# Expert blocks of 128 rows, four to a slot, in four groups of batches, with scatters and zeroed tails spread over the steps

### What does this kernel compute?

```python
x = layernorm(x + attention(x))              # x: (16, 512, 256)
probs = softmax(x.reshape(-1, 256) @ gate_w.T)      # 32 experts
top_w, top_idx = top_k(probs, 8); top_w /= sum(top_w)
comb = sum over k of one_hot(top_idx) * top_w
for guw, dw, w_e in experts:                 # gate/up 256 -> 2*128, down 128 -> 256
    g, u = split(x @ guw.T)
    out += (u * silu(g)) @ dw.T * w_e
x = layernorm(x + out)
```

### What was edited?

Blocks have 128 rows in place of 256, and a slot is four of them, taken as two pairs: a pair is moved in by two transfers, transposed into one bank, copied once, and moved out by two transfers. Gate and up take 48 matmuls of 128 columns a slot in place of 24 of 256; down and the transposes keep their number. The groups are 5, 5, 4 and 2 batches, with 48, 48, 40 and 24 slots, 160 in all; the sums of the first group begin beside slot 52 (84 before) and the last group has 64 gathers (96 before). There is a fourth table, ScalarE's tanh takes four pieces a slot in place of two, and VectorE keeps a quarter of the row copies after the sums have begun. Scatters, eight at a time before, are put at single steps over 26 steps, and the zeroed tails, 32 at once before, go out one a step.

```diff
-BLK = 256
-GROUPS = ((0, 8), (8, 13), (13, 16))
+BLK = P
+SB = 4
+GROUPS = ((0, 5), (5, 10), (10, 14), (14, 16))
 NG = len(GROUPS)
 GMAX = max(hi - lo for lo, hi in GROUPS)
 RS = [(hi - lo) * T + BLK for lo, hi in GROUPS]
 NDUMMY = 32
 NROW = [E * rs + NDUMMY * BLK for rs in RS]
 MB = GMAX * T // BLK
-NSLOT = [((hi - lo) * T * TOPK // BLK + E) // 2 for lo, hi in GROUPS]
+NSLOT = [((hi - lo) * T * TOPK // BLK + E) // SB for lo, hi in GROUPS]
 SLOT0 = [sum(NSLOT[:g]) for g in range(NG + 1)]
 S = SLOT0[-1]
 LAG = 2
 TWO_Y = STEPS
-COMBINE = ((SLOT0[1] + 4, SLOT0[2] + 2), (SLOT0[2] + 4, SLOT0[3] + 2), (SLOT0[3] + 4, SLOT0[3] + 16))
+COMBINE = [(SLOT0[g + 1] + 4, SLOT0[g + 2] + 2) for g in range(NG - 1)] + [(S + 4, S + 12)]
 NK = COMBINE[-1][1]
 NXR = 4
 NYG = 12
...
-TPARTS = [-(-2 * n // P) for n in NSLOT]
+TPARTS = [-(-SB * n // P) for n in NSLOT]
...
+SCATTER_STEPS = 26
+
+
+def scatter_plan():
+
+    at = {}
+    for b in range(B):
+        for n in range(NT * TOPK):
+            step = (b + 1) * STEPS + SLOT_RANK + 1 + n * SCATTER_STEPS // (NT * TOPK)
+            at.setdefault(divmod(step, STEPS), []).append((b, n))
+    return at
+
+
+SCATTER_AT = scatter_plan()
...
-    return n % 2 == 1 and n // 2 + LAG < COMBINE[0][0]
+    return n % 2 == 1 and (n // 2 % 2 == 0 or n // 2 + LAG < COMBINE[0][0])
...
-        xT = pT[0][:, :, :].rearrange("p h t -> p (h t)").bitcast(F16).rearrange("p (r k t) -> p r k t", r=NXR, k=2 * NC)
+        xT = pT[0][:, :, :].rearrange("p h t -> p (h t)").bitcast(F16).rearrange("p (r j k t) -> p r j k t", r=NXR, j=2, k=2 * NC)
...
-            def clear_tails(g):
-
-                wait(sp, s_tab, g + 1)
-                for e in range(E):
-                    if e % NREG == 0:
-                        sp.load(tail_regs, ztab[0:1, g, e:e + NREG])
-                    row = sp.snap(tail_regs[e % NREG], min_val=0, max_val=NROW[g] - BLK)
-                    sp.dma_start(xsort[g][bass.ds(row, BLK), :].rearrange("(a b) c -> a (b c)", a=16),
-                                 zeros_h.rearrange("(a b) c -> a (b c)", a=16)).then_inc(s_tail, 16)
-
-            def block_in(n):
-
-                if n >= 2 * S:
+            def clear_tail(g, e):
+
+                if e == 0:
+                    wait(sp, s_tab, g + 1)
+                if e % NREG == 0:
+                    sp.load(tail_regs, ztab[0:1, g, e:e + NREG])
+                row = sp.snap(tail_regs[e % NREG], min_val=0, max_val=NROW[g] - BLK)
+                sp.dma_start(xsort[g][bass.ds(row, BLK), :].rearrange("(a b) c -> a (b c)", a=16),
+                             zeros_h.rearrange("(a b) c -> a (b c)", a=16)).then_inc(s_tail, 16)
+
+            def pair_in(p):
+
+                if p >= 2 * S:
                     return
-                g = GROUP_OF[n // 2]
-                if n == 2 * SLOT0[g]:
-                    wait(sp, s_scat, 512 * GROUPS[g][1])
-                    wait(sp, s_tail, 16 * (NG + E * (g + 1)))
-                if n == 0:
-                    wait(sp, s_st, 64 * NB)
-                wait(sp, s_xt, n - NXR + 1)
-                src = xsort[g][bass.ds(x_row(n), BLK), :].rearrange("(p m) c -> p m c", m=2)
-                sp.dma_start(xnat[:, n % NXR, :, :], src).then_inc(s_xs[n % NXR], 16)
-
-            def block_out(n):
-
-                wait(sp, s_yc[n % 2], n // 2 + 1)
-                dst = ysort[GROUP_OF[n // 2]][bass.ds(y_row(n), BLK), :].rearrange("(p m) c -> p m c", m=2)
-                sp.dma_start(dst, ysb[:, n % 2, :, :].bitcast(I32)).then_inc(s_ys[n % 2], 16)
+                r = p % NXR
+                for j in range(2):
+                    n = 2 * p + j
+                    g = GROUP_OF[n // SB]
+                    if n == SB * SLOT0[g]:
+                        wait(sp, s_scat, 512 * GROUPS[g][1])
+                        wait(sp, s_tail, 16 * (NG + E * (g + 1)))
+                    if n == 0:
+                        wait(sp, s_st, 64 * NB)
+                    if j == 0:
+                        wait(sp, s_xt, p - NXR + 1)
+                    sp.dma_start(xnat[:, r, j, :], xsort[g][bass.ds(x_row(n), BLK), :]).then_inc(s_xs[r], 16)
+
+            def pair_out(p):
+
+                wait(sp, s_yc[p % 2], p // 2 + 1)
+                for j in range(2):
+                    n = 2 * p + j
+                    sp.dma_start(ysort[GROUP_OF[n // SB]][bass.ds(y_row(n), BLK), :],
+                                 ysb[:, p % 2, j, :].bitcast(I32)).then_inc(s_ys[p % 2], 16)
 
             def sum_rows(q):
 
...
-                if e == SLOT_TAILS:
-                    for g in table_of(i - 1):
-                        clear_tails(g)
+                at = i * STEPS + e
+                for g, (lo, hi) in enumerate(GROUPS):
+                    if 0 <= at - (hi + 1) * STEPS - SLOT_TAILS < E:
+                        clear_tail(g, at - (hi + 1) * STEPS - SLOT_TAILS)
 
...
@@ -622,8 +643,8 @@
                     if i > 0:
                         end_of_batch(i, e)
                     tails(i, e)
-            for n in range(6):
-                block_in(n)
+            for p in range(NXR):
+                pair_in(p)
             for k in range(NK):
                 i, e = NB + k // STEPS, k % STEPS
                 if i == NB:
@@ -631,9 +652,9 @@
                 tails(i, e)
                 for a in range(2):
                     if k < S:
-                        block_in(2 * k + 6 + a)
+                        pair_in(2 * k + NXR + a)
                     if 0 <= k - LAG < S:
-                        block_out(2 * (k - LAG) + a)
+                        pair_out(2 * (k - LAG) + a)
                 for n in UNITS_AT.get(k - 1, ()):
...
-            def scatter(b, t):
-
-                g = batch_group(b)
-                if t == 0:
+            def at_step(i, e):
+
+                if i < NB:
+                    wait(pool, s_st, 64 * i + 2 * e)
+                else:
+                    wait(pool, s_g, (i - NB) * STEPS + e - 1)
+
+            def scatter(b, n):
+
+                g, t, k = batch_group(b), n // TOPK, n % TOPK
+                if n == 0:
                     wait(pool, s_idx, b + 1)
                     wait(pool, s_lo, b + 1)
-                for k in range(TOPK):
-                    at = idx[:, b, t * TOPK + k:t * TOPK + k + 1]
-                    pool.indirect_dma_start(xsort[g][:, :], bass.IndirectOffsetOnAxis(ap=at, axis=0),
-                                            xhl[:, t, :], None).then_inc(s_scat, 16)
+                at = idx[:, b, n:n + 1]
+                pool.indirect_dma_start(xsort[g][:, :], bass.IndirectOffsetOnAxis(ap=at, axis=0),
+                                        xhl[:, t, :], None).then_inc(s_scat, 16)
 
             def gather(n):
 
...
+                        wait(pool, s_ys[r], 32 * SLOT0[g + 1])
                 wait(pool, s_use, n - NYG + 1)
                 at = idx[:, b, t * TOPK + k:t * TOPK + k + 1]
...
-                    if e == 0 and i >= 2:
-                        scatter(i - 2, 1)
                     if e == 2 and i + 2 < NB:
                         load_x(i + 2)
-                    if e in (5, 10) and i >= 2:
-                        scatter(i - 2, (5, 10).index(e) + 2)
                     if e == SLOT_NORM[0] and has(i, 1, NB):
                         rsqrt(i - 1)
                     if e == SLOT_NORM[2] and has(i, 1, NB):
                         store_x1(i - 1)
-                    if e == 29 and has(i, 1, NB):
-                        scatter(i - 1, 0)
+                    for b, n in SCATTER_AT.get((i, e), ()):
+                        at_step(i, e)
+                        scatter(b, n)
             for n in range(B * NT * TOPK):
                 gather(n)
...
-            def block_turn(n):
-
-                if n >= 2 * S:
+            def pair_turn(p):
+
+                if p >= 2 * S:
                     return
-                k, r = BANK_X[n % 2], n % NXR
-                wait(pe, s_xs[r], 16 * (n // NXR + 1))
-                if n < 2:
+                k, r = BANK_X[p % 2], p % NXR
+                wait(pe, s_xs[r], 32 * (p // NXR + 1))
+                if p < 2:
                     wait(pe, *odd.last[k])
-                wait(pe, s_xe, n - 1)
+                wait(pe, s_xe, p - 1)
                 o = ps[:, k, :].bitcast(F16)
-                for c in range(2 * NC):
-                    for m in range(2):
-                        last = nc.tensor.transpose(o[:, c * BLK + m * P:c * BLK + (m + 1) * P],
-                                                   xnat[:, r, m, c * P:(c + 1) * P], identh[:, :])
+                for j in range(2):
+                    for c in range(2 * NC):
+                        at = (2 * NC * j + c) * P
+                        last = nc.tensor.transpose(o[:, at:at + P], xnat[:, r, j, c * P:(c + 1) * P], identh[:, :])
                 last.then_inc(s_xt, 1)
 
...
-                for a in range(2):
-                    n = 2 * s + a
-                    e, r = expert(n), n % NXR
```

(93 more changed lines are left out.)

### Where does the old version spend its time?

How to read it: one execution, slowest core, us unless ns; L and a number is a source line. 1 busy time by engine, 2 the same in 40 slices (tenths; PEclk the granted TensorE clock), 3 DMA queues, 4 the chain that set the end, 5 groups by cost and what they waited for, 6 DMA issues and landing times.

```text
span 2705.9 us, 54861 instructions
## 1 busy us (share of the span) xinstructions
PE 2032.3 (75%) x17262; PEld 1440.4 (53%) x17262; DVE 1731.2 (64%) x3701; ACT 1413.0 (52%) x2741; POOL 1154.4 (43%) x1220
## 2 busy tenths in 40 slices
PE   3887787778877577777758898699987878888600
PEld 2444444444444244444434787599976666777500
DVE  3767666676766467677645556355577777777644
ACT  1555554455544245444425666477766666777500
POOL 0005225423542333455315403100077777777777
PEclk8889888988889799999879899799999988999855
DMA  4445556455635745565464756866688888899743
GB/s 138 126 150 169 156 171 204 149 165 184 199 117 174 250 131 169 171 189 173 137 231 158 231 196 220 276 219 219 219 283 276 270 266 272 283 291 298 236 117 110
DMA packets 320531, 540.96 MB, mean 200 GB/s; under 512 B 45745, under 2 KB 166865, under 8 KB 318673
## 3 DMA queue, kind: packets, MB, share of 16 engines
q1 hardware_dynamic: 240960, 357.81, 41.6%
q0 software_dynamic: 53760, 151.06, 17.7%
q10 hardware_dynamic: 25536, 28.58, 3.4%
HBM read 292.71 MB, written 269.75 MB: 208 GB/s over the span
## 4 chain that ended last, share of the span: by engine, by line
PE 41%; DVE 21%; DMA 13%; issue 10%; ACT 6%; POOL 6%; SPq 3%; ACTq 1%; DVEq 0%; POOLq 0%
DMA ks<-y_sorted,idx 9%; PE ps L863 5%; POOL ks L693 4%; PE ps L804 4%; PE ps L829 4%; PE ps L851 3%; DVE mn L1391 3%; DVE qs L1583 3%; PE ps L936 3%; PE ps L917 2%; PE ps L919 2%; PE ps L918 2%; PE ps L876 2%; PE ps L815 2%; SPq L549 2%
## 5 line engine op out<-in xcount | busy, mean ns | idle before, releaser
L1063 ACT ACTIVATE pT<-ps 128x1024 f16<-128x1024 f16 (+4 forms) x1376 | 780.3, 587 | 521.4 <-PE ps L853 407.4
L679 POOL DMA_INDIRECT x_sorted<-xhl,idx x512 | 537.9, 1051 | 371.8 <-DVE idx L1446 220.6
L693 POOL DMA_INDIRECT ks<-y_sorted,idx x512 | 514.6, 1005 | 414.0 <-DMA y_sorted<-work 255.2
L1391 DVE TENSOR_REDUCE mn<-ps 128x1 f32<-128x512 f32 (+3 forms) x704 | 424.1, 634 | 137.4 <-PE ps L831 133.1
L917 PE MATMUL ps<-pT,gu_hi 128*128 128x256 f16 x1408 | 391.9, 278 | 106.6 <-ACT pT L1063 102.5
L829 PE MATMUL ps<-ks,qs 96*128 96x512 bf16 (+3 forms) x1024 | 316.0, 342 | 143.5 <-DVE mn L1391 74.4
L918 PE MATMUL ps<-pT,gu_hi 128*128 128x256 f16 x1408 | 391.2, 278 | 0.0
L919 PE MATMUL ps<-pT,gu_lo 128*128 128x256 f16 x1408 | 390.9, 278 | 0.0
L851 PE MATMUL ps<-qs,ks 99*128 99x512 bf16 (+3 forms) x1024 | 314.0, 328 | 0.0
L1583 DVE SCALAR_TENSOR_TENSOR qs<-ks,w,qs 128x256 f32<-128x256 f32 x448 | 216.7, 484 | 138.4 <-DMA ks<-y_sorted,idx 117.6
L863 PE MATMUL ps<-pT,vx 128*32 128x512 f32 (+3 forms) x2048 | 213.3, 492 | 75.9 <-ACT pT L1063 75.7
(11 more groups left out here) (172 smaller groups left out, 3572.6 us busy)
## 6 DMA issues: line engine op xcount, KB each, us to landing
qs<-x_sorted SPq DMA_DIRECT2D x352, 256.0 KB
y_sorted<-work SPq DMA_DIRECT2D x352, 256.0 KB
x_sorted<-zeros_h SPq DMA_DIRECT2D x99, 256.0 KB
qk_parts<-pbuf SPq DMA_DIRECT2D x64, 384.0 KB, 3.6
qs<-qk_parts SPq DMA_DIRECT2D x64, 384.0 KB, 4.3
ks<-qk_parts SPq DMA_DIRECT2D x64, 384.0 KB, 6.1
qk_parts<-pbuf SPq DMA_DIRECT2D x64, 256.0 KB, 3.6
attention<-yev ACTq DMA_DIRECT2D x64, 256.0 KB
```

The costliest lines, as they stand in the source:

```text
L679: pool.indirect_dma_start(xsort[g][:, :], bass.IndirectOffsetOnAxis(ap=at, axis=0), xhl[:, t, :], None).then_inc(s_scat, 16)
L693: pool.indirect_dma_start(yg[:, n % NYG, :].bitcast(I32), None, ysort[g][:, :], bass.IndirectOffsetOnAxis(ap=at, axis=0)).then_inc(s_yg[n ...
L1063: return nc.scalar.activation(o, i, f, **k)
L1391: V.tensor_reduce(mn[:, tt, h0:h0 + nh], ps[:, odd_bank("max", at, m), 0:nh * n].rearrange("p (a n) -> p a n", a=nh), axis=AX.X, op=ALU.ma ...
```

### What were the times without the change?

| | before |
|---|---|
| median of the timed runs | 2721.12 us |
| profiled execution: time, span | 2707.73 us, 2705.9 us |
| PE busy | 2032.3 us (75%) |
| PE weight load busy | 1440.4 us (53%) |
| VectorE busy | 1731.2 us (64%) |
| ScalarE busy | 1413.0 us (52%) |
| GpSimd busy | 1154.4 us (43%) |
| mean DMA rate | 200 GB/s |

### Faster or slower?

Run time went up by 6.4%.

The changed kernel takes 2891.97 us (median of ten runs, 2880.42 to 2904.70) against 2719.77 us before (ten runs): a ratio of 1.0639, 95% interval 1.0607 to 1.0672. The profiled execution has a span of 2903.8 us against 2705.9 us.

A forecast was written before the change was run, and what follows sets the result against it. Gathers on GpSimd were taken to bound the kernel from about 1960 us: start at 1795, plus 727 gives 2522, plus 30 and some 30 gives 2582, plus 13 to the median: 2595 us, range 2540 to 2690.

The forecast's parts named there:

- two additions of 30: 46 slots beside the first group's gathers add 30 us; three group starts with an empty queue add some 30.
- a slot costs what it did: Slots ahead of the gathers take 4.8 us, as in the earlier PE-bound stretch; 48 half-size matmuls cost what 24 did.
- The gathers' start and pace: Gathers start 32 slots earlier, at 1795 us (165 us gained); 512 at one per 1.42 us make 727 us.
- The slot of 5.6 us beside the first gathers: Beside the first group's gathers, estimated 5.6 us a slot for the DMA engines' load; 46 slots add 30 us.
- TensorE's pace: Half-size matmuls take 56 ns each, as 128-column transposes do, against 109 ns for 256 columns; TensorE should not suffer.
- The end and the tail: Shorter tail of 64 gathers and 16 slots fewer, counted inside the sum without a size of their own.
- Scatters, tails and the fourth table: Paced scatters and tails gain about what one more table costs, so no net time was counted.
- The way to slower that was named: 128-column register-weight matmuls or doubled half-size transfers lose pace: 109 ns, 7.4 us a slot, end near 2800 us; slower 0.11.

### Why was the prediction wrong?

The prediction was 2595 us, 125 us faster, because the gathers would begin 32 slots earlier. The kernel became 172 us slower. The main cause is that rows are asked for too late. SyncE asked for the rows of a block six blocks ahead of the slot that works on them; the change made this lead four pairs of half blocks, which is one slot less, and at the same time doubled the transfers that SyncE issues in order. With the lead of six put back, and nothing else, the changed kernel took 2742.3 us instead of 2892.0, and the time that the transposes waited for their rows fell from 221.6 to 6.9 us. That is 150 of the 297 us between forecast and measurement; the rest is told below.

In the forecast's own terms, the gathers were to start at 1795 us and the end to come 787 us later (727 for 512 gathers at 1.42 us, and two additions of 30). They started at 1909 us, 114 us late, and the end came 994 us later, 207 us more. With the lead put back they started at 1873 us, still 78 us late because the 52 slots ahead of them took 6.8 us each and attention ended later, and the end came 870 us later.

**The step that failed: a slot costs what it did.** The prediction took 4.8 us a slot from a stretch in which TensorE was never short of rows, and carried it to the changed kernel on the ground that 48 matmuls of 128 columns cost what 24 of 256 do; for the slots beside the first group's gathers it raised it to 5.6 us. It looked at TensorE and the load of the DMA engines and did not follow when the rows are asked for. The measured slot is 8.06 us over the phase (6.03 before), and 7.02 us with the lead put back. SyncE works in a fixed order: rows in, results out, rows in, results out, and each "out" waits for a copy of an earlier slot's results. With the lead of four, a pair's rows stand behind a copy that itself stands behind the matmuls of the slot before, so copy, issues, transfer (3.6 to 4.5 us in the turns read from the chain) and transposes form a circle. With the lead of six the same rows stand behind the copy of one slot earlier, so the path has the time of one more slot. Doubling the issues lengthens the part of the path that is SyncE's. On the kernel before, the lead of four alone cost 67 us, two transfers instead of one for each block 42 us, and both together 157 us, more than the sum.

**The gathers' start and pace.** The start at 1795 us was to come from 32 slots at about 5 us. Measured 1909 us: the 52 slots ahead of it took 395 us, 7.6 us each. For most of their time the gathers then were not what bound the kernel: 512 of them took 986 us (736 before, 727 in the forecast), GpSimd waiting 134 us between 2000 and 2400 us for VectorE's sums, which stand in the slots' order.

**The slot of 5.6 us beside the first gathers.** It was raised for the DMA engines' load, but the load was not what set it: the slots between 2000 and 2400 us took 7.8 us with the DMA engines 0.66 to 0.73 busy. With the lead put back they took 6.6 us with the engines 0.76 to 0.89 busy.

**TensorE's pace.** Half right. Where its instructions were already queued, 128-column matmuls with weights chosen by a register did start 56 ns apart, as the transposes had shown. Right after a wait they do not: in the timeline of the changed kernel (start us, length us, engine, line, tiles, shape, count, idle time before)

```profile
2171.61 0.23 PE L941 MATMUL ps<-pT,gu_hi 128*128 128x128 f16 x1 [0.20 <-issue]
2171.67 0.22 PE L942 MATMUL ps<-pT,gu_hi 128*128 128x128 f16 x1
2171.72 0.22 PE L943 MATMUL ps<-pT,gu_lo 128*128 128x128 f16 x1
2171.84 0.23 PE L941 MATMUL ps<-pT,gu_hi 128*128 128x128 f16 x1
```

the first of three comes 0.12 us behind the third. Two register instructions stand between each three. With the weights at fixed addresses, which leaves these out, and the long lead, the third is followed after 0.05 us even right after a wait:

```profile
2175.75 0.23 PE L941 MATMUL ps<-pT,gu_hi 128*128 128x128 f16 x1 [2.10 <-ACT pT L1090]
2175.81 0.22 PE L942 MATMUL ps<-pT,gu_hi 128*128 128x128 f16 x1
2175.87 0.22 PE L943 MATMUL ps<-pT,gu_lo 128*128 128x128 f16 x1
2175.92 0.22 PE L941 MATMUL ps<-pT,gu_hi 128*128 128x128 f16 x1
```

In the kernel before, with the register instructions and 256 columns, the distance was 109 ns after a wait too, so there they were hidden. Fixed addresses took 35 us off the kernel with the long lead, so this is a cost, not the main one.

**The end and the tail.** This part held: behind the last rows out the kernel spends 99 us instead of 145, a third fewer gathers.

**Scatters, tails and the fourth table.** The gain of the spread scatters and tails was set equal to the cost of the fourth table, so they were put at nothing. In the four profiles with the new order (the changed kernel and three variants of it) the first rows are asked for at 1510 to 1520 us, in the four with the old one at 1499 to 1506 us, so attention ends some 14 us later. Which part of the change costs that was not tried.

**The way to slower that was named** gave 2800 us, the nearest of what was written down, and had a part of the cause, twice as many half-size transfers. Its sum came near by luck: it put every half-size matmul at 109 ns, where 56 ns held but for one step in three behind waits. It did not have the lead, without which the doubled transfers cost 42 us on the kernel before.

**What stays open.** Even with the lead put back the kernel is 26 us slower than before instead of the 125 us faster that was forecast. Two shares of that were shown, each with the long lead: 35 us for the register instructions, and 31 us when a quarter of SyncE's block transfers went to ScalarE's queue, which also took those rows out of SyncE's fixed order. Both together were not tried; even if they added up, the kernel would be 40 us faster than before, a third of the forecast. What is left, a slot of 6.8 us with either of these two edits, lies by the traces in part with waits for the transfers of results while the DMA engines are 0.83 to 0.90 busy; that is argued from the profile and was not isolated.

Another part lies in the new groups. The sums of the third group, 128 gathers, stand beside the slots of the last one, 24 in all, and there the gathers do bind the kernel. With the lead put back, the view by stretch has for that part (us, then PE, weight load, VectorE, ScalarE, GpSimd, granted clock, DMA share, GB/s)

```profile
2458.00:2642.00 184.00, 132.24 (x1568) 112.26 (x1565) 129.43 (x277) 89.01 (x177) 144.15 (x159) 0.88 0.78 232
```

GpSimd is 0.78 busy, as in the kernel before while its gathers ran, a gather comes every 1.44 us, and at 76 matmuls a slot takes 8.9 us. So the forecast's pace of the gathers held here, and by the profile it is what these slots waited for; other groups were not tried.

### What carries over to other kernels?

When a block is cut in two, count the transfers that one queue has to issue per unit of work, in its order and with the waits between them, and keep the lead in time, not in ring places: a constant that happens to equal the number of buffers in the ring is not a lead. Before a faster start is carried through the rest of the program, check that the stretch behind it can still be fed; the busy shares of the compute engines do not show that, but the waits and the share of time in which the issuing queue is at work do.

### What did the runs show of the hardware?

Pieces of half the size cost the DMA engines little more for each byte: between 2000 and 2400 us SyncE's queue moved 73.13 MB in 52.7% of the engines' time in the kernel before (45134 packets), and 70.57 MB in 54.5% (77498 packets) in the changed kernel with the lead of six put back, which is 46 and 49 us of one engine for a MB. The Trainium skill, page "DMA: Bandwidth & Descriptors", section "Specifications", puts the smallest transfer for the full rate at 512 bytes; pieces of 1 KB agree with that here to some 7%.

What did cost was the issue: 0.54 us for each transfer at an address from a register, and with eight block transfers a slot a queue that waited for only 22 of 400 us. The same page of the Trainium skill, under "Issuing engines are not separate DMA queues", says that spreading transfers over several engines saves only the sequencer's time, "usually small relative to the DMA itself". The first half agrees: with a quarter of the block transfers on ScalarE's queue, the engines again needed 49 us for a MB. Of the second, a single issue was small here too, 0.54 us against 3.6 to 4.5 us for the transfers in the chain, but the sum of the issues on one queue was not: moving that quarter took 31 us off the kernel with the long lead.

TensorE's waits for rows went with a lower granted clock (1.00 is its upper level, 2.4 GHz; 0.50, as in the last stretch with TensorE all but idle, the lower, 1.2 GHz; a value between is the mean over a stretch): in the five stretches of 100 us from 1900 to 2400 us it was 0.86 to 0.95 in the changed kernel, and 0.98 in each of them with the lead put back. So part of what the waits cost is probably in slower matmuls; how much was not measured by itself.
